# The order of work within a step of the merged edge-encode and count pipeline of a graph network

**Profiler page.** How to read it: one execution, slowest core, us unless ns; L and a number is a source line. 1 busy time by engine, 2 the same in 40 slices (tenths; PEclk the granted TensorE clock), 3 DMA queues, 4 the chain that set the end, 5 groups by cost and what they waited for, 6 DMA issues and landing times. The chain is left out here.

```text
span 4165.9 us, 95951 instructions
## 1 busy us (share of the span) xinstructions
PE 3369.2 (81%) x24126; PEld 2981.9 (72%) x24126; DVE 2503.8 (60%) x7008; ACT 1678.7 (40%) x3639; POOL 1362.4 (33%) x1403
## 2 busy tenths in 40 slices
PE   1609999995988499999839999974999996099788
PEld 0406666664766199999819999971999996099666
DVE  4655555554344666666566666656666665698543
ACT  1403333332530155555405555541555553166000
POOL 0001111111000066677406766641676673000000
PEclk9555555556999799999979999987999998599899
DMA  0003444442853177777517777742777773221334
GB/s 25 1 21 119 147 145 143 140 141 91 275 187 128 38 208 214 212 215 215 141 50 215 214 212 215 213 122 66 216 213 213 214 214 107 56 92 62 120 135 157
DMA packets 468365, 615.81 MB, mean 148 GB/s; under 512 B 52756, under 2 KB 407887, under 8 KB 468171
## 3 DMA queue, kind: packets, MB, share of 16 engines
q1 hardware_dynamic: 403272, 426.45, 34.7%
q0 software_dynamic: 61280, 167.27, 14.8%
q10 hardware_dynamic: 3744, 21.28, 1.2%
HBM read 510.65 MB, written 104.16 MB: 148 GB/s over the span
## 5 line engine op out<-in xcount | busy, mean ns | idle before, releaser
L1439 POOL DMA_INDIRECT l_msg_got<-send_rows,l_msg_idx x1272 | 1217.3, 957 | 794.8 <-issue 527.0
L1534 PE MATMUL l_msg_ps<-l_w,l_msg_hid_t 128*128 128x128 f32 x4992 | 657.8, 274 | 0.0
L1574 ACT ACTIVATE l_msg_hid_t<-l_msg_ps 128x512 f32<-128x512 f32 x627 | 375.2, 598 | 641.5 <-PE l_msg_ps L1525 591.1
L1534 PEld LDWEIGHTS l_msg_ps<-l_w,l_msg_hid_t 128*128 128x128 f32 x4992 | 610.4, 191 | 0.0
L1519 PE MATMUL l_msg_ps<-l_msg_edge,l_we_h 128*128 128x256 f32 x2508 | 603.1, 303 | 0.0
L1467 DVE TENSOR_TENSOR l_msg_msg_b<-l_msg_ps,l_b 128x256 f32<-128x256 f32 x624 | 265.1, 425 | 328.0 <-PE l_msg_ps L1534 325.9
L1214 PE MATMUL l_spread_ps<-l_spread_parts,l_spread_at 125*125 125x384 bf16 x2500 | 431.0, 331 | 28.0 <-DMA l_spread_at<-a_cols 22.4
L1480 DVE TENSOR_TENSOR l_agg<-l_agg,l_msg_ps_a 125x256 f32 x627 | 264.2, 421 | 286.4 <-issue 286.4
L1519 PEld LDWEIGHTS l_msg_ps<-l_msg_edge,l_we_h 128*128 128x128 f32 x2508 | 432.9, 190 | 0.0
L1566 ACT CAST l_msg_near<-l_recv_hl 125x512 fp32r x630 | 390.6, 620 | 93.9 <-issue 36.0
L1513 PE MATMUL l_msg_ps<-ident,l_msg_got 128*128 128x128 f32 x2508 | 379.6, 274 | 43.3 <-DMA l_msg_got<-send_rows,l_msg_idx 43.3
(11 more groups left out here) (320 smaller groups left out, 5299.7 us busy)
## 6 DMA issues: line engine op xcount, KB each, us to landing
l_msg_edge<-edges SPq DMA_DIRECT2D x636, 256.0 KB
l_spread_at<-a_cols SPq DMA_DIRECT2D x75, 800.0 KB, 4.3
edges<-encode_both SPq DMA_DIRECT2D x100, 500.0 KB, 3.7
l_msg_rel_b<-rel_rows SPq DMA_DIRECT2D x636, 64.0 KB
encode_raw<-in_edge_attr SPq DMA_DIRECT2D x100, 250.0 KB
l_msg_got<-send_rows,l_msg_idx POOLq DMA_INDIRECT x1272
a_cols<-l_spread_at ACTq DMA_DIRECT2D x25, 800.0 KB, 8.3
l_spread_a<-a_rows SPq DMA_DIRECT2D x25, 782.0 KB, 8.6
```

Source lines behind the costliest of these rows:

```text
L1439: pool.indirect_dma_start(got[m][:, h, :], None, p_dram, bass.IndirectOffsetOnAxis(ap=idx[m][:, h:h + 1], axis=0)).then_inc(gathered[m], 16)
L1534: ins = nc.tensor.matmul(ps2[q][:, h, 0:D], hid_t[q][:, c, h * 128:(h + 1) * 128], M.w2[:, c, :], start=(c == 0), stop=(c == 1))
L1574: nc.scalar.activation(hid_t[q][:, :, :], ps1[q][:, :, :], ACT.Relu).then_inc(relu1, 1)
```

**Starting point.**

| What | Value |
|---|---|
| time before, median of 3 runs (lowest, highest) | 4170.75 us (4168.24, 4173.06) |
| the profiled execution, its own time and its span | 4167.72 us, 4165.9 us |
| TensorE, VectorE, ScalarE busy over the span | 81%, 60%, 40% |
| stretch 500 to 700 us: TensorE, VectorE, ScalarE busy | 182.25, 113.56, 75.84 us of 200 |
| the same stretch: granted TensorE clock, DMA | 0.58, 145 GB/s |
| 1 us stretches from 602 to 608 us: granted clock | 1.00 |
| 1 us stretches from 609 to 627 us: granted clock | 0.50 |

**Reference program.**

```python
# second layer, edge encoder: 50,000 x 128
e = _layer_norm(jax.nn.gelu(edges @ w_edge + b_edge), ln_e_scale, ln_e_offset)

# first and fourth layer: message sum over edges, by a dense count matrix in the kernel
msg = h[s] * norm[:, None]
out = jax.ops.segment_sum(msg, d, num_segments=n)
```

**Change tried.** The two lists of parts change their order; no part changes what it does or what it waits for. On TensorE the count products move from behind the inward transposes to the end of the step, behind the backward transposes. On ScalarE their eviction moves from behind `copy_in` to the end, behind `copy_high`. VectorE, GpSimd and SyncE keep their lists.

```diff
             pe.wait_ge(consts, 16 * (B + 1))
             pe.wait_ge(bias_split, 3)
-            pipeline(pe, STEPS, [(1, transpose_in), (0, count), (0, linear), (-3, transpose_back)])
+            pipeline(pe, STEPS, [(1, transpose_in), (0, linear), (-3, transpose_back), (0, count)])
...
-            pipeline(act, STEPS, [(1, copy_in), (0, take_counts), (0, gelu), (-4, copy_high)])
+            pipeline(act, STEPS, [(1, copy_in), (0, gelu), (-4, copy_high), (0, take_counts)])
             act.wait_ge(taken, STEPS)
```

**Forecast.** A ring through TensorE's wait for oh_r sets the pace, with TensorE still the limit after. Removing the wait gives 4125 us, the clock high throughout 3920; with three quarters of the stage high, 3970 us, range 3905 to 4128.

**After the run.** The kernel now needs 5.3% less time.

The changed kernel takes 3948.02 us (median; 3945.26 to 3955.5) against 4171.61 us before, a ratio of 0.9468 with a 95% interval of 0.9452 to 0.9484: 5.3% faster, 224 us. The profiled execution spans 3945.8 us.

What follows compares the result with a forecast made beforehand.

Steps and rivals of the forecast that it cites:

- Step 1: In the stage's ring, TensorE's wait for oh_r goes; at the lower clock 0.46 us x 100 = 46 us: 4125 us.
- Step 2: Without the wait TensorE holds the higher clock; high throughout, a 4.2 us step saves 251 us: 3920 us.
- Step 3: Forecast size: some three quarters of the stage at the higher clock, giving 3970 us for the kernel.
- Step 4: Higher-clock spells vanish; ScalarE's eviction or TensorE's low-half wait costs 0.6 us: 6.97 us a step, 4193 us; slower 0.05.
- The assumption that the count products would run no faster, and might not keep the clock up: TensorE's count products take 1.56 and 1.55 us at either clock, limited by operand reading; may not keep the clock up.

**Why the prediction was right.**

It gave 3970 us with a range of 3905 to 4128; the kernel took 3948.02 us, from 4171.61.

**The main cause.** The stage makes 100 steps; in each, TensorE multiplies edge tiles by the weights ("linear"), turns tiles, and makes products of one-hot tables ("count products"). These count products had to wait for one of the tables, oh_r, that VectorE built only after the statistics of the GELU before. That wait lay in a ring in which each part waits for the one before it (linear, GELU, statistics, oh_r, count products, linear). It was short, 0.46 us of a 6.8 us step at the lower clock and 1.28 us of a 5.4 us step at the higher, but with it TensorE got the higher clock in spells of at most 6.8 us and then the lower for up to 75 us: a mean of 0.58 from 500 to 700 us. With the count products behind linear and the backward transposes, the table is ready 2.8 us early in the step read, TensorE is busy 97% of the time, no spell at the lower clock lasts over 10.2 us, the clock is 0.91, and a step takes 4.53 us instead of 6.74. Over 99 steps that is 219 of the 224 us. That the removed wait is the cause, and not the new place of the products, is shown by a kernel that keeps the old order on TensorE and ScalarE and only has VectorE build oh_r ahead of the statistics: 3955.96 us, the same clock of 0.91.

**Step 1, "the wait goes, 46 us at the lower clock": right as a mechanism.** The wait vanished from the list. The 46 us are worked out (0.46 us times 100) and were not measured by themselves, since no run took the wait away and kept the clock low.

**Step 2, "the clock follows, and is most of the gain": right in direction and shown apart from the order of the parts; its share is an estimate.** With three extra bf16 products a step in front of the wait, and the wait kept, the kernel took 4094.05 us, 77 us less than before, with the clock at 0.86 instead of 0.58. It did more work, and still waited 0.64 us for the table in a step at the higher clock. Taking the estimated 46 us off the 219 leaves some 170 us for the clock. The two parts do not simply add, though: at the higher clock the same wait was 1.28 us a step, which is part of why the higher clock with the wait kept was worth only 77 us. What TensorE did in the stretches: busy 91% in the stage before with 0.58, 93% with the wait filled and 0.86, 97% after and 0.91; with TensorE's half of the change alone, busy 86%, and 0.50. The Trainium skill (TensorE: Matmul & The Clock Gate, Part 1) says that "the default state is throttled, and activity releases the throttle"; in these runs the trace agrees, 0.58 with the wait and 0.86 with the same wait partly filled. Busy time alone does not order all cases: the dense phase behind the stage holds 1.00 at 16.86 us busy of 20, or 84%, and in the changed kernel the clock also fell where TensorE had waited for nothing (below). Which activity counts stays open.

**Step 3, the size: too little of the higher clock, and a step at it that is slightly too short.** The forecast put three quarters of the steps at the higher clock, at 4.2 us. The 62 steps that lie wholly at it take 4.26 us on average. That is the forecast's own 4.14 for a step with six products plus what it left out: each fourth step has eight, which cost about 0.5 us more, 0.12 us a step. The share of such steps follows from the mean granted clock, 0.91 from 340 to 700 us: with levels of 0.5 and 1 that is 82% of the time, and with an estimated 6.4 us for a step at the lower clock (6.83 measured with the wait, less 0.46), 0.18 x 4.53 / 6.4 = 13% of the steps are low and 87% high. The larger share is worth some 25 us more than was forecast and the longer steps some 7 us less. That is 18 of the 22 us between 3970 and 3948; the stage gave 219 us where the forecast had 201. The forecast also used two values for a step at the lower clock without the wait, 6.28 us in its sum and 6.37 in its way to slower; on a quarter of the steps that is a matter of 2 us.

**Step 4, the way to slower, a wait for the low half brought back by the eviction's place: did not occur, but it is real.** With the count products moved and the eviction left ahead of the GELU, this ring closed: a wait for the low half of 1.04 us a step on average (at most 1.2) at the backward transposes, the clock at 0.50, 7.47 us a step, 4243.77 us. The only difference to the full change is the eviction's place, so moving it too is what avoids the ring. The eviction's move alone gives no gain (4178.57 us, 0.17% slower than before).

**The assumption that the count products would run no faster, and might not keep the clock up.** The first half held: six of them take 1.52 us at the higher clock after the change, against 1.55 at the lower before. The second did not come true as far as feared: TensorE is busy with such products for 71.56 of the 200 us from 500 to 700 us, over a third, and the clock is still 0.91. Whether they have a part in the falls that remain was not tried. That their operand reading limits them was not measured either. The Trainium skill (SBUF — State Buffer, Door 1: The DMA port swizzle) tells of 16-byte lines in SBUF, where an access that crosses to a new line costs more; both tables are read with a step of eight bf16 values, 16 bytes. No run here changed that stride, so it remains an explanation that was only argued.

What remains in the stage is spread thin. Over 340 to 700 us TensorE waits 4.4 us for raw tiles and 4.1 us for the low half. Putting the count stores in ScalarE's queue cut the first to 1.4 and raised the second to 7.5, with the time unchanged at 3947.74 us. The 9% or so of clock that is still missing has no cause shown here. Late raw tiles came shortly before some of its falls, but waits are not the whole cause, as this fall of the changed kernel shows. First start and duration of TensorE's products:

```profile
428.10 1.14 PE L880 MATMUL encode_ps_lin<-encode_wt,encode_raw_t 128*125 128x128 f32 x8
...
429.58 1.98 PE L868 MATMUL encode_ps_c<-encode_oh_s,encode_oh_r 128*128 128x125 bf16 x8
...
432.57 2.03 PE L880 MATMUL encode_ps_lin<-encode_wt,encode_raw_t 128*125 128x128 f32 x8
```

Then two windows: length, busy time of TensorE, its weight loads, VectorE, ScalarE and GpSimd, granted clock, DMA share, GB/s:

```profile
430.00:432.50 2.50, 2.50 (x13) 1.55 (x11) 2.50 (x14) 1.16 (x2) 0.33 (x1) 1.00 0.85 298
432.50:435.00 2.50, 2.50 (x12) 2.43 (x12) 1.14 (x3) 1.03 (x4) 0.70 (x1) 0.53 0.38 112
```

TensorE had no wait between 425.56 and 432.57 us, and the granted clock fell from 1.00 to 0.5 at about 432.6; the same eight products with the weights took 2.03 us there instead of 1.14. The clock fell 18 times in the stage before and 18 times after. What the change altered is how long it stayed down.

**What to carry to other kernels.**

Here TensorE was 91% busy at a mean of 0.58 of its clock, and removing a wait of 0.46 us a step saved 2.2 us a step. In a stage like it, look at the granted clock and at the spells in which it was high, and work out the step at that clock with the wait taken out. An engine that works in order turns any part that waits for another engine into a wait of everything behind it, so put the part with the latest input where its input has had the longest time, and move its consumer on the other engine too: here TensorE's half of the reordering alone cost 1.8%. To see whether the clock matters apart from a wait, fill the wait with work that is thrown away.

**What the runs showed of the hardware that was not expected.**

Added work made the kernel faster: three bf16 products of 500 columns a step, 0.80 us at the higher clock, raised the granted clock from 0.58 to 0.86 and took 77 us off. The clock can also fall behind a stretch in which TensorE waited for nothing, as at 432.6 us of the changed kernel. The issue of a count store on SyncE's queue took 2.56 us in the faster stage (median of 100; 0.74 before), while the DMA engines were at a share of 0.62; in ScalarE's queue the same store's issue took 0.34 us. With the stores moved there the kernel took 3947.74 us instead of 3948.02, so the long issue cost next to nothing of its time.
